# The low part of the gate and up weights, subtracted on DVE or on POOL

### Which function is being tuned?

```python
def _gemma_mlp(x, gate_w, up_w, down_w):
    g = jnp.einsum('bsh,hi->bsi', x, gate_w)
    u = jnp.einsum('bsh,hi->bsi', x, up_w)
    return jnp.einsum('bsi,ih->bsh', jax.nn.gelu(g, approximate=True) * u, down_w)
...
x = x + _L0_cond_ref(...)   # sum over experts of we * _gemma_mlp, plus the shared one
x = x + _L1_cond_ref(...)   # base product, bias, low-rank product weighted by cond_8
x = x + _L2_cond_ref(...)   # weights mixed over 8 groups by cond_8, masked; bias
x = x + _L3_cond_ref(...)   # the same with other weights
```

### Which lines change?

For the 46 chunks from `PLAIN` on, the subtraction `gu_low = gu_raw - gu_high` over blocks 1 to 7 (128 x 896) leaves POOL's queue and enters DVE's, behind the low part of hidden half 0 of the turn. The first two chunks, whose subtraction was on DVE already, keep theirs.

```diff
             def gate_up_low(c):            # POOL
-                s = c % WS
-                pool.wait_ge(guh_done, c + 1)
-                if c == PLAIN:
-                    pool.wait_ge(gul_done, PLAIN)
-                pool.tensor_tensor(gu_low[:, s, 1:8, :], gu_raw[:, s, 1:8, :], gu_high[:, s, 1:8, :].bitcast(F32),
-                                   ALU.subtract).then_inc(gul_done, 1)
...
             for c in range(ALL):           # POOL
-                if PLAIN <= c + 2 < ALL:
-                    gate_up_low(c + 2)
                 if PLAIN < c + 3 < ALL:
                     gate_up_sums(c + 3)
...
             def gate_up_low(c):            # DVE
+                s, first, last = c % WS, (0 if c < PLAIN else 1), (4 if c < PLAIN else 8)
                 dve.wait_ge(guh_done, c + 1)
-                dve.tensor_tensor(gu_low[:, c, 0:4, :], gu_raw[:, c, 0:4, :], gu_high[:, c, 0:4, :].bitcast(F32),
-                                  ALU.subtract).then_inc(gul_done, 1)
+                dve.tensor_tensor(gu_low[:, s, first:last, :], gu_raw[:, s, first:last, :],
+                                  gu_high[:, s, first:last, :].bitcast(F32), ALU.subtract).then_inc(gul_done, 1)
...
                 hidden_low(c, 0)           # DVE, the loop over chunks
                 if c == CHUNKS:
                     x1(0, 1)
+                if c + 2 < ALL:
+                    gate_up_low(c + 2)
                 if c == PLAIN + 1:
                     router_weights()
```

More of the change, by code:

```diff
@@ L347, in gate_up_sums @@
                                    ).then_inc(gusum_done, 1)
-            def gate_up_low(c):
-                s = c % WS
-                pool.wait_ge(guh_done, c + 1)
-                if c == PLAIN:
-                    pool.wait_ge(gul_done, PLAIN)
-                pool.tensor_tensor(gu_low[:, s, 1:8, :], gu_raw[:, s, 1:8, :], gu_high[:, s, 1:8, :].bitcast(F32),
-                                   ALU.subtract).then_inc(gul_done, 1)
             def mix_second(q, b):
```

### Where does the old version spend its time?

One profiled execution on the slowest core, in us unless ns is written; L12 is line 12 of the kernel. 1 busy time (PEld: TensorE's weight loads), 2 busy tenths in 40 slices (PEclk: granted clock), 3 DMA queues, 4 the chain that ended last, 5 costly groups with the idle time before them and its releaser, 6 DMA issues.

```text
span 433.7 us, 5857 instructions
## 1 busy us (share of the span) xinstructions
PE 399.8 (92%) x1725; PEld 317.9 (73%) x1725; DVE 341.2 (79%) x473; ACT 266.8 (62%) x471; POOL 271.6 (63%) x241
## 2 busy tenths in 40 slices
PE   6989798888888899899899998999999999999996
PEld 3767586667776677678687876787888788888874
DVE  2888879899998998987988888768767865676764
ACT  2666454666656656567566757665667666767554
POOL 2798579978887798867875554435633653376100
PEclk9999899999999999999999999999999999999999
DMA  6921122221331213112112111111211113120002
GB/s 163 375 70 48 36 82 71 68 85 38 97 95 52 85 38 97 36 38 73 37 39 73 36 41 49 59 37 39 71 38 38 36 51 109 61 62 25 14 0 97
DMA packets 19647, 28.83 MB, mean 66 GB/s; under 512 B 2464, under 2 KB 8992, under 8 KB 19616
## 3 DMA queue, kind: packets, MB, share of 16 engines
q1 hardware_dynamic: 19120, 27.93, 20.8%
q10 hardware_dynamic: 432, 0.53, 0.4%
q0 software_dynamic: 64, 0.00, 0.3%
HBM read 26.36 MB, written 2.10 MB: 66 GB/s over the span
## 4 chain that ended last, share of the span: by engine, by line
PE 41%; DVE 33%; issue 9%; ACT 8%; SPq 3%; POOL 2%; DMA 2%; ACTq 0%; DVEq 0%; POOLq 0%
DVE hidden L629 10%; PE gate L796 5%; DVE h_low L634 4%; PE gate L798 4%; PE gate L797 4%; PE acc L796 4%; PE acc L797 4%; PE acc L798 4%; DVE up L640 4%; DVE r L665 3%; PE up L796 3%; DVE dn_low L611 3%; PE up L798 3%; ACT t L478 3%; PE up L797 3%
## 5 line engine op out<-in xcount | busy, mean ns | idle before, releaser
L354 POOL TENSOR_TENSOR gu_low<-gu_raw,gu_high 128x896 fp32r<-128x896 f32 x46 | 98.7, 2146 | 115.4 <-ACT gu_high L429 115.2
L634 DVE TENSOR_TENSOR h_low<-hidden,h_high 128x512 fp32r<-128x512 f32 x96 | 92.1, 960 | 40.5 <-ACT h_high L450 39.9
L450 ACT CAST h_high<-hidden 128x512 fp32r<-128x512 f32 x96 | 59.7, 622 | 95.3 <-DVE hidden L629 95.0
L444 ACT ACTIVATE gelu<-gate 128x512 f32<-128x512 f32 x96 | 57.6, 600 | 41.4 <-PE gate L798 41.4
L796 PE MATMUL gate<-xb_high,gu_high 128*128 128x512 f32 x192 | 75.8, 395 | 5.0 <-DVE xb_low L594 2.6
L796 PE MATMUL acc<-h_high,dn_high 128*128 128x512 f32 x192 | 75.8, 395 | 1.1 <-DVE h_low L634 1.1
L797 PE MATMUL acc<-h_high,dn_low 128*128 128x512 f32 x192 | 75.3, 392 | 0.0
L797 PE MATMUL gate<-xb_high,gu_low 128*128 128x512 f32 x192 | 75.2, 392 | 0.0
L798 PE MATMUL gate<-xb_low,gu_high 128*128 128x512 f32 x192 | 75.2, 392 | 0.0
L798 PE MATMUL acc<-h_low,dn_high 128*128 128x512 f32 x192 | 75.2, 391 | 0.0
L796 PE MATMUL up<-xb_high,gu_high 128*128 128x512 f32 x96 | 40.7, 424 | 22.1 <-DVE up L640 21.7
(11 more groups left out here) (123 smaller groups left out, 723.7 us busy)
## 6 DMA issues: line engine op xcount, KB each, us to landing
gu_raw<-w_gate_up SPq DMA_DIRECT2D x48, 256.0 KB, 2.7
dn_raw<-w_down SPq DMA_DIRECT2D x48, 128.0 KB, 2.0
g<-mix SPq DMA_DIRECT2D x16, 256.0 KB, 3.4
outT<-y SPq DMA_DIRECT2D x8, 256.0 KB, 2.2
x<-xT SPq DMA_DIRECT2D x2, 512.0 KB, 7.6
x<-xT ACTq DMA_DIRECT2D x2, 256.0 KB, 6.6
x<-xT SPq DMA_DIRECT2D x2, 256.0 KB, 6.8
m<-mask SPq DMA_DIRECT2D x2, 256.0 KB, 5.8
```

The source lines that it names most:

```text
L354: pool.tensor_tensor(gu_low[:, s, 1:8, :], gu_raw[:, s, 1:8, :], gu_high[:, s, 1:8, :].bitcast(F32), ALU.subtract).then_inc(gul_done, 1)
L444: act.activation(gelu[:, t, :], (bank_x, bank_z)[t][:], ACT.Gelu_apprx_tanh).then_inc(gelu_done[t], 1)
L450: act.copy(h_high[:, c % 2, t, :], hidden[:, t, :]).then_inc(hh_done[t], 1)
L634: dve.tensor_tensor(h_low[:, c % 2, t, :], hidden[:, t, :], h_high[:, c % 2, t, :].bitcast(F32), ALU.subtract).then_inc(hl_done[t], 1)
```

### How long did it take before?

| | us |
|---|---|
| median of 3 runs | 435.36 |
| lowest, highest | 435.12, 435.92 |
| the profiled execution: its own time | 435.55 |
| its span, first to last instruction | 433.7 |

### What was expected?

The prediction took DVE to bound the early turns, with PE busier later (77.3 of 80 us); about 8 us in early turns plus 8 us in late ones made 16 us, so 451 us, range 437 to 465.

### Faster or slower?

The kernel now needs 2.7% more time.

| | before | with the change |
|---|---|---|
| median, us | 435.64 (435.12 to 436.27, 4 runs) | 448.19 (445.72 to 453.59, 4 runs) |
| ratio | | 1.0269, 95% interval 1.0222 to 1.0315 |
| span of the profiled execution, us | 433.7 | 451.8 |
| mean granted clock in it | 0.996 | 0.965 |

The profiled execution of the changed kernel is the slowest of its four (453.59 us against 445.72 to 448.60 us, with spans of 443.9 to 446.8 us and a clock of 0.977 to 0.981), so the ratio leaves it out, and its trace shows some 6 us more than an ordinary execution loses.

A forecast was written before the change was run, and what follows sets the result against it.

The forecast's parts named there:

- the path that it named: Subtraction before the second hidden step delays h_high, ACT's copy of the seed, then the up-bank sum PE waits for.
- In the early turns DVE, busy for 73.4 of 80 us, bounds the turn.: From 100 to 180 us DVE, working 73.4 of 80 us against PE's 71.7, bounds the turn.
- DVE gets about 1.1 us per turn, 51 us in all.: DVE's queue: the 896-element subtraction adds about 1.1 us in each of 46 turns, 51 us more work.
- 10 to 20 us come back, so DVE ends 30 to 40 us busier.: DVE's SBUF-only operations stretch less without POOL's gu_low: 10 to 20 us back, DVE 30 to 40 us busier.
- The subtraction, right before the second hidden step, delays the path to PE.: In DVE's queue after h_low: it delays h_high, ACT's seed copy and the up-bank sum; 16 us over all turns.
- About 8 us in the early turns, one half us per turn.: Early stage, where nearly all the delay shows: about 16 turns x 0.5 us net = 8 us.
- About 8 us in the late turns, 0.3 us each, with half a microsecond of slack on PE.: Later turns, PE slack roughly half a microsecond each: about 28 turns x 0.3 us = 8 us.
- The other side: Early turns: removing POOL's 1.9 us stretch of DVE saves 0.5 us on some 16 turns, 427 us; chance of faster 0.13.

### Why was the prediction right?

The change cost 12.6 us (448.19 against 435.64; ratio 1.0269) where the forecast summed up 16 us, and the path that it named is the one that the runs show. That the sizes came so near is in part luck, as the steps below tell. The main cause is the place of the subtraction, not the engine: it stands on DVE ahead of the hidden of half 1, and so it delays the cast on ACT, ACT's two copies, and the sum that PE waits for. With the same subtractions on DVE, moved only behind that hidden, the kernel took 430.15 us; that is 18 us less than with the change, although DVE was busier (365.6 against 357.2 us). In turns 5 to 11, at a granted clock of 1.00 in both, the same move took the time from 63.7 to 59.8 us.

- *In the early turns DVE, busy for 73.4 of 80 us, bounds the turn.* Too simple. With the subtraction behind the hidden DVE had more to do, and turns 5 to 11 took 59.8 us against 63.4 before; so the order of the chain through DVE, ACT and PE set the turn, not DVE's load.
- *DVE gets about 1.1 us per turn, 51 us in all.* Right: 1.08 us undisturbed, 55.2 us in all, with the turns where POOL held it up to 2.18 us.
- *10 to 20 us come back, so DVE ends 30 to 40 us busier.* Too small. DVE's busy time for its other work fell by 35 to 39 us, 16 us of it in the low parts of the hidden and most of the rest in other operations on SBUF, and DVE ended 16 us busier. With the subtraction cut short in its place the kernel took 428.02 us: the relief alone is worth 7 us or more on the path.
- *The subtraction, right before the second hidden step, delays the path to PE.* Right, though in turns 3 to 18 the third layer's mix stands between the two: its full length in that place costs 19 us over the short one. The sum held only the net of delay and relief, 0.5 and 0.3 us per turn chosen by judgement. The runs put the delay at 19 us and the relief at 7 us; that their net, 12 us, lies near 16 is in part luck.
- *About 8 us in the early turns, one half us per turn.* The size was near: of the 12.6 us, 4.5 fall to the late half (below), which leaves 8.1. The spread was not. Starts of DVE's sum into the up bank, in the profiled executions, give the stages:

| us | before | changed | subtraction moved behind the hidden | subtraction cut short |
|---|---|---|---|---|
| start to turn 5 | 59.3 | 64.9 | 59.7 | 60.8 |
| turns 5 to 15 | 99.1 | 100.5 | 94.0 | 94.0 |
| turns 16 to 22 | 57.6 | 64.2 | 58.8 | 57.8 |
| turns 23 to 46 | 200.3 | 204.8 | 197.6 | 198.9 |
| behind that | 17.4 | 17.4 | 17.4 | 17.5 |

  In turns 5 to 15 relief and delay cancel (+1.4 us). The loss sits in the first turns, +5.6 us, and in turns 16 to 22, +6.6 us. POOL's masks, during which POOL and DVE hold each other up, lengthen two turns in every kernel: 10.31 and 9.46 us before, 9.81 and 9.68 us with the subtraction cut short, 11.37 and 10.94 us with the change. Only with the change is the second of them followed by a slow turn: 9.93 us at a clock of 0.66, where it took 7.15 us with the subtraction cut short. The column of the change adds up to 451.8 us, 18.1 more than before, while the medians differ by 12.6; so some 5 us of the two figures are not part of the 12.6.
- *About 8 us in the late turns, 0.3 us each, with half a microsecond of slack on PE.* Half: with only the late chunks moved to DVE the kernel took 439.94 us, 4.5 us more than before. The slack was smaller than said, for PE was idle for 2.75 of the 80 us from 260 us on, some 0.3 us per turn. A plain late turn lasts 7.48 us in both kernels, so PE hides the delay; most of the cost falls on turns where the change of batch or the later layers add to DVE's queue (turns 24, 27 and 28, +2.4 us of it).
- *The other side: POOL's subtraction might stretch DVE by 1.9 us on nearly every early turn.* It did not. In the turns around 120 us the low part of the hidden took 1.02 to 1.16 us beside POOL; 2.60 us came three times among the 96.

A lower granted clock was no term of the forecast, and it fell to 0.965 to 0.981. It is not the whole cause: in the 38 turns in which the changed kernel has a clock of 0.99 or 1.00 it takes 332.0 us, against 319.3 with the subtraction moved behind the hidden and 324.6 before. In the seven turns with a lower clock it takes 68.1 us, against 59.9 and 60.2. How much of these 8 us is the clock's is not shown. With matmuls of zeros put into PE's gaps turns 20 and 21, at a clock of 1.00, took 18.65 instead of 20.87 us, but the whole kernel took 451.19 us, with some 9 us of zeros that met no gap.

Why POOL holds DVE up is stated by the Trainium skill, SBUF — State Buffer, section "SBUF: two separate sides": DVE operations with two SBUF inputs share a port pair with POOL that one of them holds for a whole instruction. The trace agrees: hidden of half 0, with one operand in PSUM, takes 0.74 us beside POOL, and the subtractions on SBUF alone go from 0.69 to 1.78 and from 1.08 to 2.18 us.

### What carries over to other kernels?

Ask of an operation that moves to another engine where it stands in that queue, and what the next operation there releases: the same 1.1 us in each of 46 turns cost 19 us ahead of a chain that goes through three engines, and about 2 us behind its first step, in a wait that the engine had anyway. A queue's idle time is worth only as much as its position; look for the wait that recurs every turn (here DVE's for ACT's cast, 0.69 us) and fill that. Where two engines hold each other up, count what both do: relieving POOL of 99 us gave DVE 35 to 39 us of busy time back.

### What did the runs show that was not expected?

An engine can be busier and the kernel faster: DVE at 365.6 us of busy time gave 430.15 us, and at 357.2 us gave 448.19 us. And two queues that take turns add up: in turn 20, beside POOL's mask, four DVE operations in a row took 1.18, 1.78, 2.18 and 1.78 us, where they take 0.42, 0.69, 1.08 and 0.74 alone, 4 us in one turn; PE's 3.07 us of idleness behind that was followed by the 1.2 GHz level for about 6 us.
